# State-space scan: the skip product as a diagonal matrix product in PSUM, and y moved out by ScalarE

## The diff under test

`skip` leaves VectorE. Two diagonal matrices of D, `DD`, are made once on VectorE. TensorE opens the sum of y in `ABANK` with the product of `DD` and `U`, one for each chunk, ahead of the first `total` of a sequence; this may start when the y of the sequence before has been moved out. ScalarE moves the finished y from PSUM to `GT` in one instruction of 512 columns (`y_copy`), in step 1 behind the decays of piece 2 and the weighing of piece 0. `gate` waits for `y_copy` in place of `skip`.

```diff
@@ -1415,10 +1415,11 @@
                 WT = tb("m_weighed", [P, NW, TPB, DIN])
                 DU = tb("m_du", [P, 2, CH, SEQ])
                 GT = tb("m_gt", [P, CH, SEQ])
+                DD = tb("m_D_diagonal", [P, CH, P])
                 SP = tb("m_softplus", [P, CH, SEQ])
                 HB = Y[:, :, :].rearrange("p t d -> p (t d)").rearrange("p (k n c s) -> p k n c s", n=PN, c=CH, s=SEQ)
                 names2 = ("a_ready zeroed abs exp ln dt_ready du_ready da_ready dbx_ready h_ready hc_vector hc_used "
-                          "ct_psum ct_ready t_psum wt_ready wt_used skip_ready g_ready o_psum z_ready stat").split()
+                          "ct_psum ct_ready t_psum wt_ready wt_used diagonal_ready yc_ready g_ready o_psum z_ready stat").split()
                 R = {n: sem("s_" + n) for n in names2}
                 rows_in = sem("s_rows_in")
                 b_in = [sem(f"s_b_in_{k}") for k in range(NPC)]
@@ -1509,7 +1510,7 @@
 
                         def gate(i, m):
                             for ch in range(CH):
-                                e.wait_ge(R["skip_ready"], i * CH + ch + 1)
+                                e.wait_ge(R["yc_ready"], i + 1)
                                 e.tensor_tensor(GT[:, ch, :], GT[:, ch, :], rows(ZS, ch, i), ALU.mult).then_inc(R["g_ready"], 1)
 
                         def step(k, piece, sequence):
@@ -1566,6 +1567,11 @@
                                      .then_inc(R["wt_ready"], 1)
                             return of
 
+                        def y_copy(i, m):
+                            past(e, R["o_psum"], i, alone=True)
+                            e.wait_ge(R["wt_used"], (i + 1) * NA)
+                            e.activation(GT[:, :, :].rearrange("p c s -> p (c s)"), ps[:, ABANK, :], ACT.Copy).then_inc(R["yc_ready"], 1)
+
                         def z_copy(i, m):
                             wait_alone(e, R["o_psum"], i + 1)
                             e.activation(flat(Z[:, bass.ds(i * TPB, TPB), :]), ps[:, TBANK, 0:SEQ], ACT.Copy).then_inc(R["z_ready"], 1)
@@ -1574,6 +1580,8 @@
                             for s in range(PN):
                                 piece(1, decays(s))
                                 piece(-1, weigh(s), TURNED)
+                            if k == 1:
+                                sequence(1, y_copy)
                             if k == 4:
                                 sequence(1, z_copy)
                             if k == 2:
@@ -1583,6 +1591,8 @@
                     @block.vector
                     def _(e):
                         e.memset(ps[:, DA_BANK:DA_BANK + 4, 0:2 * SEQ:SEQ], 0.0).then_inc(R["zeroed"], 1)
+                        for ch in range(CH):
+                            e.tensor_scalar(DD[:, ch, :], ident[:, :], D[:, ch:ch + 1], None, ALU.mult).then_inc(R["diagonal_ready"], 1)
 
                         def steps_out(i, m):
                             v = DT[:, :, bass.ds(i, 1), :].rearrange("p c a s -> p c (a s)")
@@ -1605,13 +1615,6 @@
                             e.tensor_tensor(HB[:, k % NH, :, :, :], states(), CB[:, v, :, :].unsqueeze(2).to_broadcast([P, PN, CH, SEQ]), ALU.mult)\
                              .then_inc(R["hc_vector"], 1)
 
-                        def skip(i, m):
-                            e.wait_ge(R["wt_used"], (i + 1) * NA)
-                            past(e, R["o_psum"], i)
-                            for ch in range(CH):
-                                e.scalar_tensor_tensor(GT[:, ch, :], rows(U, ch, i), D[:, ch:ch + 1], ps[:, ABANK, ch * SEQ:(ch + 1) * SEQ],
-                                                       ALU.mult, ALU.add).then_inc(R["skip_ready"], 1)
-
                         def stats(i, m):
                             wait_alone(e, R["z_ready"], i + 1)
                             for t in range(TPB):
@@ -1620,8 +1623,6 @@
 
                         def step(k, piece, sequence):
                             piece(0, scan)
-                            if k == 1:
-                                sequence(1, skip)
                             piece(0, outputs, VECTOR)
                             if k == 7:
                                 sequence(1, stats)
@@ -1665,13 +1666,16 @@
                                 ins.then_inc(R["wt_used"], 1)
 
                         def total(i, m, k):
+                            if k == VECTOR[0]:
+                                e.wait_ge(R["diagonal_ready"], CH)
+                                past(e, R["yc_ready"], i)
+                                for ch in range(CH):
+                                    e.matmul(ps[:, ABANK, ch * SEQ:(ch + 1) * SEQ], DD[:, ch, :], rows(U, ch, i), start=(ch == 0), stop=False)
                             e.wait_ge(R["hc_vector"], i * NV + VECTOR.index(k) + 1)
-                            if k == VECTOR[0]:
-                                past(e, R["skip_ready"], i * CH)
                             for n in range(PN):
                                 for ch in range(CH):
                                     ins = e.matmul(ps[:, ABANK, ch * SEQ:(ch + 1) * SEQ], ident[:, :], HB[:, k % NH, n, ch, :],
-                                                   start=(k == VECTOR[0] and n == 0 and ch == 0), stop=False)
+                                                   start=False, stop=False)
                             ins.then_inc(R["hc_used"], 1)
 
                         def project(i, m):
```

## The program it belongs to

```python
dt = jax.nn.softplus(dt_low @ W_dt + b_dt)
A = -jnp.exp(A_log)

def step(h, inp):
    dt_t, B_t, C_t, x_t = inp
    dA = jnp.exp(A * dt_t[..., None])
    h = h * dA + (x_t * dt_t)[..., None] * B_t[:, None, :]
    y = jnp.einsum('bdn,bn->bd', h, C_t)
    return (h, y)
...
_, ys = jax.lax.scan(step, h0, xs)
y = ys.swapaxes(0, 1) + xb * D
out = y * silu(z)
return out @ W_out
```

## The kernel as it stood

| | |
|---|---|
| median of 3 runs | 1995.26 us |
| profiled execution | 1994.92 us, span 1993.1 us |
| TensorE, matmul (PE) busy | 1605.1 us, 81% |
| VectorE (DVE) busy | 1572.7 us, 79% |
| ScalarE (ACT) busy | 1441.4 us, 72% |
| GpSimd (POOL) busy | 1163.8 us, 58% |
| the scans (L1599), all 128 | 291.7 us, 2.28 us each |
| mean granted TensorE clock | 0.932 of full speed |

### Profiler output for the unedited kernel

The page is one execution under the profiler, slowest core; times in us unless marked ns, Lnnn a source line. Parts: engine busy times, 40 slices in busy tenths (PEclk is TensorE's granted clock), DMA queues, the critical chain, the costliest instruction groups (busy, mean ns, idle before and its releaser), DMA issues. The chain is left out here.

```text
span 1993.1 us, 44907 instructions
## 1 busy us (share of the span) xinstructions
PE 1605.1 (81%) x12188; PEld 1201.1 (60%) x12188; DVE 1572.7 (79%) x4356; ACT 1441.4 (72%) x4477; POOL 1163.8 (58%) x1700
## 2 busy tenths in 40 slices
PE   3888888884699999987899999895967777777576
PEld 2666666663366666676466666684645555555365
DVE  4887777787699999844799999666769999999844
ACT  2997888897477777733577777545878788888645
POOL 1665555565567777632577777531048888888501
PEclk8998989997799999989899999997989899999888
DMA  5100000000000000000000000000044444444001
GB/s 164 26 2 2 1 2 1 1 1 2 1 1 0 0 0 0 1 1 1 1 2 0 0 0 0 1 1 0 8 121 132 118 124 126 126 126 127 22 13 42
DMA packets 47606, 64.78 MB, mean 33 GB/s; under 512 B 8948, under 2 KB 21472, under 8 KB 47328
## 3 DMA queue, kind: packets, MB, share of 16 engines
q1 hardware_dynamic: 47456, 63.19, 11.4%
HBM read 60.55 MB, written 2.62 MB: 32 GB/s over the span
## 5 line engine op out<-in xcount | busy, mean ns | idle before, releaser
L785 POOL TENSOR_SCALAR w_probs<-w_probs,w_sum 128x192 f32<-128x192 f32 (+1 forms) x512 | 251.9, 512 | 188.9 <-DVE w_sum L919 187.8
L467 POOL TENSOR_SCALAR a_probs<-a_probs,a_sum 128x256 f32<-128x256 f32 x512 | 242.9, 496 | 173.0 <-DVE a_sum L569 172.9
L1507 POOL TENSOR_TENSOR Y<-m_b_rows,m_du 128x1024 f32<-128x1024 f32 x128 | 300.7, 2365 | 56.0 <-PE ps L1673 39.0
L836 ACT ACTIVATE w_probs<-w_scores,w_min 128x192 f32<-128x192 f32 (+1 forms) x512 | 212.1, 417 | 105.9 <-DVE w_min L913 105.0
L508 ACT ACTIVATE a_probs<-a_scores,a_min 128x256 f32<-128x256 f32 x512 | 253.7, 501 | 22.0 <-DVE a_min L563 22.0
L1551 ACT ACTIVATE ps<-m_dt,m_A 128x255 f32 (+1 forms) x512 | 217.4, 471 | 30.3 <-DVE Y L1599 30.0
L563 DVE CUSTOM_DVE_ANT_0 a_scores<-ps,a_dist 128x256 f32<-128x256 f32 x512 | 186.4, 420 | 61.0 <-PE ps L647 35.2
L775 POOL TENSOR_TENSOR w_rs<-w_qk,w_xpos 128x256 f32<-128x256 f32 x256 | 207.3, 840 | 33.4 <-DVE w_qk L889 30.7
L965 PE MATMUL ps<-w_qkv,w_hT 128*128 128x512 f32 x384 | 199.9, 658 | 5.1 <-DVE w_hT L876 5.1
L1673 PE MATMUL ps<-Y,ident 128*128 128x256 f32 x512 | 138.5, 418 | 54.1 <-DVE Y L1605 54.1
L658 PE MATMUL ps<-ident,a_probs 128*128 128x128 f32 x1024 | 149.9, 286 | 11.3 <-POOL a_probs L467 5.3
(11 more groups left out here) (204 smaller groups left out, 4116.3 us busy)
## 6 DMA issues: line engine op xcount, KB each, us to landing
m_b_rows<-m_bc_rows SPq DMA_DIRECT2D x128, 256.0 KB, 4.3
m_c_rows<-m_bc_rows SPq DMA_DIRECT2D x64, 256.0 KB, 3.2
X<-in_x SPq DMA_DIRECT2D x4, 512.0 KB, 6.8
out_x<-X SPq DMA_DIRECT2D x8, 256.0 KB, 2.7
w_qkv<-in_wqkv SPq DMA_DIRECT2D x2, 768.0 KB, 4.3
a_copies_in<-in_copies SPq DMA_DIRECT2D x1, 1024.0 KB, 6.2
g_w<-in_w SPq DMA_DIRECT2D x2, 341.0 KB
a_rope<-in_rope SPq DMA_DIRECT2D x1, 512.0 KB, 3.9
```

Of the source, the lines that this page charges most:

```text
L467: e.tensor_scalar(pr, pr, SM[:, u, 4 * q + j:4 * q + j + 1], 1.0, ALU.mult, ALU.mult).then_inc(S["n_ready"], 1)
L785: e.tensor_scalar(pr, pr, SM[:, m, s, j:j + 1], 1.0, ALU.mult, ALU.mult).then_inc(S["n_ready"], 1)
L836: e.activation(PR[:, t, s, j, to:to + n], SBS[:, s, j, 0:n], ACT.Exp, scale=-1.0, bias=MN[:, m, s, j:j + 1], accum_out=SM[:, m, s, j:j + 1 ...
L1507: e.tensor_tensor(HB[:, k % NH, :, :, :], BB[:, k, :, :].unsqueeze(2).to_broadcast([P, PN, CH, SEQ]), DU[:, m, :, :].unsqueeze(1).to_broad ...
```

## Timing with the edit

About level: a run takes 0.46% more time than it did.

The kernel with the change takes 2001.73 us (median of 9 runs, 1995.78 to 2003.73), the kernel before in runs beside it 1993.51 us (9 runs, 1986.44 to 1995.75). The ratio is 1.0046, 95% interval 1.0033 to 1.006: slower by 8 us, where 2001 us had been predicted.

A forecast was written before the change was run, and what follows sets the result against it. VectorE was nearly full, but ScalarE's chain to the fifth scan was to make it wait: 0.4 us a sequence, times sixteen, about +6 us, giving 2001 us, between 1987 and 2012.

The forecast's parts named there:

- ScalarE would be what VectorE waits for: State-space stage: ScalarE's copy of y, some 0.63 us, makes VectorE spend the freed 0.85 us a sequence waiting.
- 0.62 us of idle time: ScalarE's idle time before the fifth scan, awaiting transposes; the copy eats it or the transposes come later by as much.
- 0.4 us a sequence: Net loss picked from a fifth scan 0.2 to 0.85 us later; times sixteen sequences, about +6 us.
- the loss at the fifth scan: Fifth scan of a sequence: starts 0.2 to 0.85 us later, through ScalarE's copy or later transposes.
- VectorE's own work sets the time behind it: Behind the fifth scan, VectorE's own work was to set the time again.
- the size of what VectorE gets back: Dropping the skip: about 0.85 us a sequence, 13.6 us over sixteen, if VectorE alone set the pace.
- the size of TensorE's products: Two more 256-column products ahead of the sum of y: 0.5 to 0.8 us, opening only after the copy ends.
- What the prediction left to a range: the clock: TensorE's granted clock: entered only as the 0.5 to 0.8 us spread for the two added products.
- Off the path, as assumed: GpSimd's gate and the one-time making of the diagonals were taken to be off the path.

## Afterwards

### Why the prediction was right

**The cause.** The change took work from VectorE, which looked saturated, and gave ScalarE a copy in a chain that had no room for it: at the full clock a sequence became 0.44 us longer, 24.85 against 24.41 us. The clearest number: with the diagonal products kept and y moved by VectorE in place of ScalarE, the kernel took 1990.90 us, that of before 1990.16 us (ratio 1.000, 0.9986 to 1.0014), while the change takes 2001.73 us against 1993.51 us (1.0046). A second copy on ScalarE took 2012.30 us, ratio 1.0111. And where products of zeros kept TensorE busy in two of its waits, cutting ScalarE's copy from 512 to 16 columns brought 2000.50 us down to 1983.25 us. Of the 13.3 us by which thirteen sequences of these two differ, 5.3 us are the longer chain and 8.0 us stretches at TensorE's lower clock, which came behind its longer wait for the copy.

**Right: ScalarE would be what VectorE waits for.** The prediction said that ScalarE works through decays, softplus and weighings up to the fifth scan with only 0.62 us of idle time, so that a copy put there turns VectorE's freed time into a wait. At the full clock ScalarE's last decays were done 0.18 us ahead of the eighth scan before the change. When that scan waits for them, it starts 0.11 us behind their end, so some 0.07 us were slack; the copy makes the chain 0.47 us longer, and about 0.40 us of the 0.44 us follow from that. Leaving the diagonal products out did not change the sequence (24.87 us), a copy of 16 columns brought it back to that of before (24.46 us), and a second copy of 512 added 0.49 us (25.34 us). That the short copy only came back, and gained nothing on the 24.41 us of before, shows that VectorE's freed time was worth nothing here even with a copy that is almost free.

**Near in its sum, partly by luck, and not right in its places.** The forecast had 0.4 us a sequence, 6 us in all; measured were 0.44 us a sequence at the full clock, 0.24 us in the mean of thirteen sequences of one profile each (25.20 to 25.44 us), and 8.2 us between the medians. The sum had no term for sequences lengthened by the lower clock, which moved these means, and its 0.4 us was picked from between 0.2 and 0.85 us, with two prices that were wrong (below). It also put the loss at the fifth scan, 0.2 to 0.85 us later, and said that VectorE's own work sets the time behind it. At the full clock the fifth scan comes only 0.05 us later after the second scan (9.79 to 9.84 us), and the other 0.39 us are lost between there and the next sequence (12.43 to 12.82 us), where the eighth scan now waits 0.26 us: the chain does not let go at the fifth scan, it runs through TensorE's projection and transposes and ScalarE's next weighing to the eighth. What the prediction described, a fifth scan held up by late transposes, was seen in two of the thirteen sequences, in which TensorE ran the first sum of y at the lower clock and the scan waited 1.76 us.

**Wrong: the size of what VectorE gets back.** The two skip instructions were priced at 0.85 us a sequence. From the second scan to the weighing behind it the time fell from 2.95 to 2.38 us, 0.57 us. The weighing needs the scan's own result and now starts 0.11 us after the scan's end; with the skip between them it started 0.08 us before the skip's end. So even with every other engine free the gain would have been some 9 us and not 13.6 us.

**Wrong: the size of TensorE's products.** They were taken for 0.5 to 0.8 us, by reading the eight records of a sum as eight products; the code has four there, so each shows as two records, and the two diagonal products show as four. From their start to that of the next product they took 0.96 us at the full clock and 1.64 us in a sequence at the lower one. At the full clock that is hidden: TensorE had the next transposes done at 1636.83 and ScalarE came to weigh them at 1637.41.

**What the prediction left to a range: the clock.** Some sequences took 25 to 27 us before and after, with TensorE at the lower of its two levels for a while. The Trainium skill, page "TensorE: Matmul & The Clock Gate", section "What's actually happening", gives these as 1.2 and 2.4 GHz; the trace agrees, with the same eight records of a sum in 1.89 us at a granted clock of 1.00 and in 3.37 us where it was 0.64 on the mean. In the two profiles of before and after, what a sequence took beyond its time at the full clock was 0.79 us before and 0.59 us after on the mean, so that in this pair the stage grew by 4.1 us and not by sixteen times 0.44 us, 7.0 us. How much of the 8.2 us between the medians comes from the clock was not separated for this kernel. The equal parts outside the stage grew by 4.7 us in this pair. Over eight profiles of this study these parts took between 1570.9 us, with ScalarE copying twice, and 1580.5 us, with the change: they did not follow ScalarE's copy.

**Off the path, as assumed:** GpSimd's gate and the two diagonals, made once in 0.28 us each. From 1500 to 1800 us of the profile after, no group of VectorE's or TensorE's instructions has a wait for GpSimd among its main ones.

### What to carry to other kernels

An engine that is 96% busy (346.07 of 360 us in the stage before) and hardly waits can have another right behind it: before moving work off it, measure how long before each use the neighbour's result was ready. That slack (here 0.18 us less the 0.11 us in which the scan starts) bounds the gain, and not the freed time (0.57 us). An idle stretch of the receiving engine counts only if what ends it does not itself hang on that engine: ScalarE's idle 0.91 us ahead of a weighing, before the change, ended with transposes that came behind its own work. The Trainium skill, page "Perfetto Trace Analysis", section "Optimizing Scalar/DVE Operations", says that with VectorE saturated "offloading some work to Scalar (or even GPSIMD) may make sense"; here it cost 0.46%, because the receiving engine's chain was as long as the saturated one's. Count how many records one product makes in the profile (two here), and take the price of an instruction from the start-to-start of its neighbours rather than from its own duration.

### What had not been expected of the hardware

Less work on TensorE went with a slower kernel. Without the two diagonal products of a sequence the mean granted clock over 360 us of the stage fell from 0.96 to 0.92 and the time rose from 1.0046 to 1.0092 of before. Four products of zeros a sequence, with the copy cut to 16 columns, raised it from 0.93 to 1.00 and the time fell from 1998.78 to 1983.25 us, below the kernel before (1990.71 us in the runs beside it). With the full copy the same products changed little: 0.96 to 0.97, and 2001.73 to 2000.50 us.

Falls came where TensorE had no wait above 1.8 us. With the full copy and the zeros, six of thirteen sequences had one after TensorE had waited 1.79 us for y (the sum then took 3.37 us in the one shown, 1.89 us where there was none). The wait alone does not decide it, for six sequences with the same wait had no fall. With the wait at 1.38 us, by the 16-column copy, and the same zeros, there was none in 360 us.

ScalarE's copy of 512 columns shows 0.60 us in its own record, and the next instruction starts 0.48 us after the copy's start; of 16 columns 0.18 us, and the next starts 0.06 us after it.
